# Eigenvector factors whose lanes end at their block's edge

### Which function is being tuned?

```python
def _L0_gnn_ref(features, A, W1, b1, W2, b2):
    deg = jnp.sum(A, axis=0) + jnp.sum(A, axis=1) - jnp.diagonal(A)
    d_inv_sqrt = jnp.where(deg > 0, jax.lax.rsqrt(deg), 0.0)
    L = jnp.diag(deg) - A
    L_norm = d_inv_sqrt[:, None] * L * d_inv_sqrt[None, :]
    _, U = jnp.linalg.eigh(L_norm)
    agg = jnp.einsum('mn,bnd->bmd', U.T, features)
    h = jax.nn.relu(agg @ W1 + b1)
    out = h @ W2 + b2
    return jnp.einsum('nm,bmd->bnd', U, out)
```

### Which lines change?

A lane now starts at the leaf that begins its block and is carried only toward one edge, so that the downward factor has lane l only in the odd blocks' rows of its order, and the upward one likewise from the other side: at leaf j the row has 1 + (number of ones in j's five bits) lanes. The row's off-diagonal magnitude at a block's start and end is added to lam-d by small matmuls in TensorE, and GpSimd makes copies of e in the new order with zeros at the cuts. The pivots go into a ring of four leaves; ScalarE copies each lane of a finished leaf to an array of its own, in which one row holds both directions of a cut lane. The ratio, the clamp and the scan of a cut lane are then one instruction each for both directions, and ScalarE brings the twist flags into the same order. The core of the diff:

```diff
+def lanes_at(j):
+
+    return [0]+[l for l in range(1,LANES) if j>>(LEVELS-l)&1]
...
-        ek=sb1("e_lanes",[P,N+1,LANES])
-        fac=[sb1("fac_down",[P,N,LANES,NT]),sb1("fac_up",[P,N,LANES,NT])]
...
+        whole=[sb1("pivots_down",[P,NT,N]),sb1("pivots_up",[P,NT,N])]
+        cut=[sb1(f"pivots_to_cut{l}",[P,NT,2,N//2]) for l in range(1,LANES)]
+        ecut=[sb1(f"e_to_cut{l}",[P,2,N//2]) for l in range(1,LANES)]
...
+            @block.gpsimd
+            def _(pool):
+                for l in range(1,LANES):
+                    h=N>>l
+                    odd=lambda a: a.rearrange("p (b two h) -> p b two h",two=2,h=h)[:,:,1,:]
+                    blocks=lambda a: a.rearrange("p (b h) -> p b h",h=h)
+                    nc.gpsimd.tensor_copy(blocks(ecut[l-1][:,0]),odd(e[:,1:N+1])).then_inc(ecut_copied,1)
+                    nc.gpsimd.tensor_copy(blocks(ecut[l-1][:,1]),odd(e[:,0:N][:,::-1])).then_inc(ecut_copied,1)
+                pool.wait_ge(ecut_copied,2*(LANES-1))
+                for l in range(1,LANES):
+                    h=N>>l
+                    nc.gpsimd.memset(ecut[l-1][:,:,h-1::h],0.0).then_inc(ecut_copied,1)
+                pool.wait_ge(ecut_copied,3*(LANES-1))
...
+                        if j:
+                            at=place(dr,0)*w
+                            nc.tensor.matmul(ld[:,at+w-NT:at+w],ident[:],ea[:,e_at(starts):e_at(starts)+1].broadcast_to([P,NT]),start=False,stop=False)
+                        if ending:
+                            at=place(dr,LEAF-1)*w
+                            nc.tensor.matmul(ld[:,at+w-ending:at+w],ident[:],ea[:,e_at(finishes):e_at(finishes)+1].broadcast_to([P,ending]),start=False,stop=False)
+                        ins=nc.tensor.matmul(full.rearrange("p (r k) -> p r k",k=w),ident[:],neg_d[:,leaf*LEAF:(leaf+1)*LEAF].unsqueeze(2).broadcast_to([P,LEAF,w]),start=False,stop=True)
...
+            @block.scalar
+            def _(act):
+                for j in range(NL):
+                    act.wait_ge(row,ops_through(j))
+                    leaf=ring[:,j%DEEP]
+                    for a,l in enumerate(lanes_at(j)):
+                        for dr in range(2):
+                            src=leaf[:,dr,:,a*NT:(a+1)*NT].rearrange("p r g -> p g r")
+                            if l==0: dst=whole[0][:,:,j*LEAF:(j+1)*LEAF] if dr==0 else whole[1][:,:,N-(j+1)*LEAF:N-j*LEAF][:,:,::-1]
+                            else:
+                                at=(j>>(LEVELS-l+1))*(N>>l)+j*LEAF%(N>>l)
+                                dst=cut[l-1][:,:,dr,at:at+LEAF]
+                            ins=nc.scalar.copy(dst,src)
+                    ins.then_inc(leaf_copied,1)
+                act.wait_ge(leaf_copied,NL)
...
-                for l in range(LANES):
-                    for i in range(2):
-                        k.inc(nc.vector.tensor_tensor(ends[:,:,i,l,:],lam[:].unsqueeze(1).broadcast_to([P,NL,NT]),d[:,i*(LEAF-1):N:LEAF].unsqueeze(2).broadcast_to([P,NL,NT]),ALU.subtract))
-                v.wait_ge(step,k.at())
-                for l in range(1,LANES):
-                    h=N>>l; n=(1<<l)-1; m=h//LEAF
-                    k.inc(nc.vector.memset(ek[:,h:N:h,l],0.0))
-                    cut=ea[:,h:N:h].unsqueeze(2).broadcast_to([P,n,NT])
-                    for rows in (ends[:,m:NL:m,0,l,:],ends[:,m-1:NL-1:m,1,l,:]):
-                        k.inc(nc.vector.tensor_tensor(rows,rows,cut,ALU.add))
-                v.wait_ge(step,k.at())
-                link(nc.vector.scalar_tensor_tensor(out=e2l[:],in0=ek[:,0:N+1:LEAF,:],scalar=-1.0,in1=ek[:,0:N+1:LEAF,:],op0=ALU.mult,op1=ALU.mult))
+                nc.vector.scalar_tensor_tensor(out=ea[:],in0=e[:],scalar=-1.0,in1=e[:],op0=ALU.mult,op1=ALU.max).then_inc(rows_ready,1)
+                nc.vector.scalar_tensor_tensor(out=e2[:],in0=e[:],scalar=-1.0,in1=e[:],op0=ALU.mult,op1=ALU.mult).then_inc(rows_ready,1)
+                v.wait_ge(rows_ready,2)
+                nc.vector.tensor_scalar(e2[:],e2[:],-E2_MIN,None,ALU.min).then_inc(rows_ready,1)
+                v.wait_ge(rows_ready,3)
...
                     for u in range(LEAF):
-                        for op in range(4):
+                        first=u==0
+                        going_on=w-NT if first else w
+                        less=lambda dr,lo,hi: LD[j%DEEP][dr][:,place(dr,u)*w+lo:place(dr,u)*w+hi]
+                        if j or not first:
                             for dr in range(2):
-                                q=u if dr==0 else LEAF-1-u
-                                i=leaf[dr]*LEAF+q
-                                back=i-1 if dr==0 else i+1
-                                S,W=us[:,dr,0],us[:,dr,1]
-                                end=ends[:,leaf[dr],0 if q==0 else 1,:,:]
-                                before=pivots(dr,back) if 0<=back<N else first[:]
-                                if op==1 and u>0 or op==2 and u<LEAF-1: continue
-                                if at[dr]: v.wait_ge(row,at[dr])
-                                if op==0 and u==0:
-                                    r.inc(nc.vector.tensor_tensor(lanes(W),lanes(before),e2l[:,leaf[dr]+dr,:].unsqueeze(2).broadcast_to([P,LANES,NT]),ALU.mult))
-                                elif op==0:
-                                    less=LD[j%DEEP][dr][:,q*LW:(q+1)*LW] if u<LEAF-1 else end.rearrange("p l g -> p (l g)")
-                                    r.inc(nc.vector.scalar_tensor_tensor(out=S,in0=before,scalar=e2[:,i+dr:i+dr+1],in1=less,op0=ALU.mult,op1=ALU.add))
-                                if op==1:
-                                    r.inc(nc.vector.tensor_tensor(lanes(S),lanes(W),end,ALU.add))
-                                if op==2:
-                                    r.inc(nc.vector.tensor_scalar(S,S,PIVOT,None,ALU.add))
-                                if op==3:
-                                    r.inc(nc.vector.reciprocal(pivots(dr,i),S))
+                                i=j*LEAF+u if dr==0 else N-1-(j*LEAF+u)
+                                before=pivots(dr,j-1,LEAF-1,0,going_on) if first else pivots(dr,j,u-1,0,w)
+                                v.wait_ge(row,at[dr])
+                                r.inc(nc.vector.scalar_tensor_tensor(out=state[:,dr,0:going_on],in0=before,scalar=e2[:,i+dr:i+dr+1],in1=less(dr,0,going_on),op0=ALU.mult,op1=ALU.add))
                                 at[dr]=r.at()
-                    assert r.at()==(j+1)*LEAF_OPS
+                        if first:
+                            for dr in range(2):
+                                r.inc(nc.vector.reciprocal(pivots(dr,j,0,going_on,w),less(dr,going_on,w)))
+                                if j==0: at[dr]=r.at()
+                        if j or not first:
+                            for dr in range(2):
+                                v.wait_ge(row,at[dr])
+                                r.inc(nc.vector.reciprocal(pivots(dr,j,u,0,going_on),state[:,dr,0:going_on]))
+                                at[dr]=r.at()
+                    assert r.at()==ops_through(j)
...
             @block.scalar
             def _(act):
-                def lane_of(dst, dr, l):
-                    nc.scalar.copy(dst[:],fac[dr][:,:,l,:].rearrange("p r g -> p g r")).then_inc(copied,1)
-                for dr in range(2): lane_of(lane[dr],dr,0)
-                for l in range(1,LANES):
+                def twist_of(l):
+                    h=N>>l
+                    if l>=3: act.wait_ge(cut_swept,l-2)
                     for dr in range(2):
-                        act.wait_ge(swept,2*l-1+dr)
-                        lane_of((g0,g1)[dr],1-dr,l)
-                    if l==1:
-                        act.wait_ge(sq,1)
-                        nc.scalar.activation(sc(Y),sc(NRM),ACT.Sqrt).then_inc(rt,1)
+                        for g in range(NT):
+                            src=hot[:,g] if dr==0 else hot[:,g,::-1]
+                            nc.scalar.copy(hot_cut[l%2][:,g,dr].rearrange("p (b h) -> p b h",h=h),src.rearrange("p (b two h) -> p b two h",two=2,h=h)[:,:,1,:]).then_inc(hot_copied,1)
+                act.wait_ge(hot_ready,NT)
+                twist_of(1); twist_of(2)
+                act.wait_ge(sq,1)
+                nc.scalar.activation(sc(Y),sc(NRM),ACT.Sqrt).then_inc(rt,1)
+                for l in range(3,LANES): twist_of(l)
...
-                def sweep(l):
+                flat=lambda a: a[:].rearrange("p g r -> p (g r)")
+                def sweep_whole():
                     for dr in range(2):
-                        if l: v.wait_ge(copied,2*l+1+dr)
-                        rat=(g0,g1)[dr]
-                        src=lane[1-dr] if l==0 else rat
-                        k.inc(nc.vector.scalar_tensor_tensor(out=rat[:],in0=src[:],scalar=1.0/PIVOT,in1=ek[:,dr:N+dr,l].unsqueeze(1).broadcast_to([P,NT,N]),op0=ALU.min,op1=ALU.mult))
```

(20 more changed lines are left out.)

### What did one profiled run look like?

How to read it: one execution, slowest core, us unless ns; L and a number is a source line. 1 busy time by engine, 2 the same in 40 slices (tenths; PEclk the granted TensorE clock), 3 DMA queues, 4 the chain that set the end, 5 groups by cost and what they waited for, 6 DMA issues and landing times. The chain is left out here.

```text
span 4786.7 us, 57194 instructions
## 1 busy us (share of the span) xinstructions
PE 3332.2 (70%) x10847; PEld 2149.1 (45%) x10874; DVE 3754.8 (78%) x24070; ACT 1622.6 (34%) x5446; POOL 11.5 (0%) x16
## 2 busy tenths in 40 slices
PE   4777777777777767887756666544107898999859
PEld 3555555566665557776422222222003443432337
DVE  7989889999999999998989999999994313322457
ACT  2444443333333333332332222100142325433555
POOL 0000000000000000000000000000000000000000
PEclk6555555555555555555988788766558999999879
DMA  0000000000000000000000000000002000000001
GB/s 9 1 1 1 1 1 1 1 1 1 1 1 1 1 1 1 1 1 1 1 1 1 1 1 1 1 1 1 0 0 61 1 0 0 0 0 0 1 0 36
DMA packets 14152, 16.12 MB, mean 3 GB/s; under 512 B 571, under 2 KB 10214, under 8 KB 13798
## 3 DMA queue, kind: packets, MB, share of 16 engines
q1 hardware_dynamic: 13798, 12.48, 1.0%
HBM read 8.28 MB, written 4.19 MB: 3 GB/s over the span
## 5 line engine op out<-in xcount | busy, mean ns | idle before, releaser
L231 PE MATMUL ps<-dot_parts,ones 128*128 128x2 f32 x766 | 224.6, 363 | 355.0 <-DVE dot_parts L407 354.0
L231 PEld LDWEIGHTS ps<-dot_parts,ones 128*128 128x128 f32 x766 | 191.8, 311 | 542.2 <-DVE dot_parts L407 541.5
L211 PE MATMUL ps<-ident,vectors 128*128 128x128 f32 x1148 | 344.3, 438 | 125.6 <-DVE vectors L460 125.6
L656 ACT ACTIVATE sturm_signs<-sturm_products,sign_bias 128x576 bf16<-128x576 f32 x160 | 124.0, 775 | 580.3 <-DVE products_mark L683 580.3
L277 ACT ACTIVATE refl<-ps,tiny 128x1 f32<-128x1 f32 x511 | 133.4, 261 | 521.2 <-PE ps L221 340.0
L1553 PE MATMUL ps<-h_features,WihT 128*128 128x512 f32 (+1 forms) x504 | 285.6, 725 | 11.5 <-ACT gates L1576 10.4
L356 DVE CUSTOM_DVE_ANT_0 products<-ps,UT 128x511 f32<-128x511 f32 (+58 forms) x589 | 257.9, 479 | 34.3 <-PE ps L211 30.6
L211 PEld LDWEIGHTS ps<-ident,vectors 128*128 128x128 f32 x1148 | 191.5, 213 | 158.8 <-DVE vectors L460 158.2
L291 ACT ACTIVATE vectors<-WihT,refl 128x4 f32<-128x4 f32 (+2 forms) x383 | 115.0, 300 | 430.5 <-DVE refl L413 376.9
L356 DVE CUSTOM_DVE_ANT_0 products<-ps,U 128x499 f32<-128x499 f32 (+62 forms) x559 | 240.0, 471 | 26.5 <-PE ps L211 23.1
L738 DVE TENSOR_TENSOR sturm_products<-x_times_p,e_times_p 128x64 f32<-128x64 f32 x1120 | 245.1, 219 | 0.0
(11 more groups left out here) (550 smaller groups left out, 9133.0 us busy)
## 6 DMA issues: line engine op xcount, KB each, us to landing
out_dram<-x SPq DMA_DIRECT2D x16, 256.0 KB, 2.3
adj<-in_adj_dram SPq DMA_DIRECT2D x1, 1024.0 KB, 5.7
l2w_in<-in_L_gnn_W_dram SPq DMA_DIRECT2D x2, 128.0 KB
Wqkv<-in_L_gnn_Wqkv_dram SPq DMA_DIRECT2D x1, 192.0 KB
L_gnn_W<-in_L_gnn_W_dram SPq DMA_DIRECT2D x2, 64.0 KB
L_gnn_Wg<-in_L_gnn_Wg_dram SPq DMA_DIRECT2D x2, 64.0 KB
x<-in_x_dram SPq DMA_DIRECT2D x4, 0.5 KB
L_gnn_Wo<-in_L_gnn_Wo_dram SPq DMA_DIRECT2D x1, 64.0 KB
```

The lines of the kernel that those rows point to most:

```text
L211: ins=nc.tensor.transpose(XR[:,t*P:(t+1)*P],XG[:,t,X_:X_+1].broadcast_to([P,P]),ident[:])
L231: nc.tensor.matmul(dots(m),ones[:],dp[:],start=True,stop=True).then_inc(dot_ps,1)
```

### How fast was the old version?

| what | before |
|---|---|
| median of the timed runs | 4786.02 us |
| span of the profiled execution | 4786.7 us |
| VectorE (DVE) busy | 3754.8 us, 78% |
| TensorE (PE) busy | 3332.2 us, 70% |
| ScalarE (ACT) busy | 1622.6 us, 34% |
| first to last reciprocal of the factor loop | 3072.8 to 3418.1 us |
| vectors from factors, first copy to last scaling | 3419.2 to 3597.5 us |

### Faster or slower?

New time over old: 0.974, so faster.

| | before | after |
|---|---|---|
| median of the timed runs | 4786.11 us (4 runs) | 4661.49 us (4660.17 to 4662.74, 4 runs) |
| span of the profiled execution | 4786.7 us | 4660.2 us |
| VectorE busy | 3754.8 us | 3635.8 us |
| ScalarE busy | 1622.6 us | 1634.8 us |
| first start of a loop reciprocal to last | 3072.8 to 3418.1 us | 3066.3 to 3356.3 us |

The ratio is 0.974, with a 95% interval of 0.9726 to 0.9754: 124.6 us less.

A forecast was written before the change was run, and what follows sets the result against it. VectorE was taken to bound the factor loop and the lane sweeps behind it. Savings of 53+6+8+5+54+3 = 129 us gave a forecast of 4657 us, range 4630 to 4684 us.

The forecast's parts named there:

- narrower rows: Factor loop: four instructions a row carry on average 14 elements, not 24; 0.10 us less a row, 53 us in all.
- leaf ends: Factor loop: the leaf's extra additions go, a pair of narrow reciprocals comes; about 6 us less.
- preparation before the loop: Ahead of the factor loop: the 3.4 us lane copy of e and the leaf ends go; about 8 us less.
- ScalarE's copies behind the loop, less the last leaf's: Behind the loop: two 5.3 us ScalarE copies leave the path, about 3 us of narrow copies return; net 5 us.
- uncut sweep, e read plainly: Uncut sweep behind the loop: contiguous e gains 3 us.
- five cut sweeps: Lane sweeps behind the loop: each falls from 18.8 us to about 8 us, 54 us for five.
- The rival: Factor loop: 224 narrow ScalarE copies at 2 us hold up the leaf-pivot ring; about 4819 us; chance of slower 0.03.
- what might save less: Factor loop: the row's latency, once narrow, may save less than the elements do; no size given.

The follow-up runs named there:

- a smaller form of the changed kernel: Changed kernel with GpSimd's copies mid-loop, copies and one reciprocal moved, later iota wait, sign operations side by side: 4652.65 us with 12 added matmuls, 4644.81 with 20.

### Why was the prediction right?

The time fell by 124.6 us because VectorE, which was busy for nearly all of this part of the kernel, got less to do in two places of about equal size: the factor loop's rows became narrower, and the five cut sweeps became one instruction where there had been two. With the joined sweeps alone, on the old 24-element factors, the kernel took 4730.5 us against 4788.9 us, 58 us less; with the changed kernel's rows widened again to 24 elements in 480 of the 512 rows, its loop took 334.2 us against 289.6 us, 44.6 us more (the kernel 4709.7 us, 2.6 us of it an added memset).

Point by point, in the traces of before and after:

| step | predicted | measured |
|---|---|---|
| narrower rows | 53 us | about 48 us (the 44.6 us of 480 rows, scaled to 512) |
| leaf ends | 6 us | about 7 us (what is left of the loop's 55.3 us; no run shows it alone) |
| preparation before the loop | 8 us | 6.3 us |
| ScalarE's copies behind the loop, less the last leaf's | 5 us | 4.1 us |
| uncut sweep, e read plainly | 3 us | 3.0 us |
| five cut sweeps | 54 us | 53.8 us |
| sum | 129 us | 122.4 us |

The nearly 4 us that the two traces differ by behind the eigenvectors, and 0.2 us ahead of them, make up the 126.5 us between the two profiled spans. Those 4 us are not the change's: the stretch from the end of the eigenvectors to the end was 1189.1 us before, 1185.1 us in the first trace of the changed kernel, and 1189.6 us in a second.

The mechanism was right and the sizes of some terms were off. The rows were put at 10.4 ns an element, 3.2 for each of two reciprocals, from the durations of a short and a long one, and 2 for each of two scalar_tensor_tensors, an estimate. The traces show 9.0 (0.65 us at 24 elements, 0.47 us at 4) to 9.3 (the run with the widened rows), and otherwise shared out. From the start of the reciprocals to the next row it is 0.22 us at 4 elements and 0.37 us at 24, 7.5 ns an element where 6.4 were expected; from the start of the scalar_tensor_tensors to the reciprocals it is 0.25 to 0.28 us at every width, where 4 ns an element were expected. Taking a duration's slope for what an instruction costs its successors was the error: too little for the reciprocals, too much for the others, and by luck the two nearly cancel.

The fixed time of the scalar_tensor_tensors is VectorE's own and not a wait for results: an added instruction that depends on nothing in the row started, as the reciprocals had, only 0.27 us after the pair's start and cost 0.071 us a row, 34 us in all. Part of it is the reading of a per-row number from a column: with a constant in its place, so that the pivots are not the matrix's, the rows became 0.07 us shorter, 37 us in all. What the rest of it is stays open. The other part of a row looks like a wait for a result where the row is narrow, which the prediction named as what might save less: the first reciprocal of 12 elements lasts 0.22 us, and the next row, which needs it, starts 0.27 us after the reciprocal's start, hardly behind its end. No run tests that; if it holds, the growth of this part is that of one reciprocal's duration, and not of what two of them take up.

The preparation gained 6.3 and not 8 us because VectorE's first instructions ran beside GpSimd's new copies of e: 0.66 and 0.88 us in place of 0.43 and 0.69. With the copies held back to the middle of the loop (one execution) those durations came back and the preparation was about 0.5 us shorter. It also waited 0.85 us for the first matmuls of TensorE, which had been hidden by the longer preparation.

The rival, that the narrow ScalarE copies hold up the ring of pivots and end at 4819 us, did not come true: it put a copy at 2 us, they took 0.34 us each, and ScalarE waited 242.5 us for VectorE over the loop.

A part of the sweeps' gain needed none of the new structure: the old ratio read e in steps of 24 bytes and took 3.78 us, 2.29 us with e laid out plainly, and this alone was worth 0.4% (ratio 0.9961, 0.9947 to 0.9976). With it VectorE waited 0.84 us in a sweep for a ScalarE copy; the joined sweeps, which also halve VectorE's own work, were worth 58 us.

### What carries over to other kernels?

Where one engine is busy from end to end, the sum of its long instructions' durations predicts well, stage by stage (here 54 us for the cut sweeps against 53.8), and putting two long instructions of which half the data is needed into one saves what one of them lasts. For short instructions read the distance from one start to the next, at two sizes, and not the durations: here the reciprocals' part of a row fell with the width and the scalar_tensor_tensors' did not. Before cutting an operand in half, look at its step: a plain layout can be had without any new structure.

### What did the runs show of the hardware?

- GpSimd's copies stretched long VectorE instructions on SBUF (513 elements, two SBUF inputs: 0.69 to 0.88 us; 512 elements, one input: 0.43 to 0.66) and were stretched themselves, from 0.40 to 0.86 us; the loop's short instructions were as long beside them as without (0.36 and 0.34 to 0.35 us for the two pairs of a row of 12 elements). The Trainium skill's page "SBUF — State Buffer" (section SBUF: two separate sides) describes a pair of ports for which VectorE and GpSimd contend, as an exclusive lock held for a whole instruction, for VectorE instructions with two SBUF inputs or in a two-port mode; the long instructions agree in kind, and the loop's scalar_tensor_tensors have one of their two tensors in PSUM.
- A scalar_tensor_tensor that reads its number from a column cost the row about 0.035 us more than one with a constant (0.07 us a pair), at 4 elements as at 20.
- TensorE's clock at the start of the back transformation, after more than 100 us without work, was at the lower level (0.50 of 2.4 GHz) for 16 us in two of three traces (the kernel before once, the changed kernel twice) and for 4 us in the third, with the last stretch 4 to 4.5 us longer in those two. In the kernel before with 15 added matmuls, the last of which ended 1.5 us before this stage, it was 1.00 from the start and the kernel 6.6 us faster (ratio 0.9986, 0.9977 to 0.9995); in a smaller form of the changed kernel with 12, the last of which ended 3.1 us before, it was 0.50, and with 20, the last of which ended 0.7 us before, 1.00. So such a stretch differs between executions by some microseconds that no edit explains.
